# Layer 1 attention: queries and keys projected feature-major, score layout put together by transfers inside SBUF, norms applied to V and in the epilogue

### Which function is being tuned?

```python
h = _layernorm(x) * (1 + ca) + sa          # ca, sa: per batch and feature
q = (h @ Wq.T).reshape(b, t, 16, 16); k = (h @ Wk.T)...; v = (h @ Wv.T)...
q = layer_norm(q * gamma + beta)           # over the 16 features of a head
k = layer_norm(k * gamma + beta)
attn = einsum('bqhd,bkhd->bhqk', q * 16 ** -0.5, k) ** 2, causal
o = einsum('bhqk,bkhd->bqhd', attn, v) / (attn.sum(-1) + 1e-5)
x = x + ga * (o @ Wo.T)
```

### Which lines change?

In layer 1, `project_columns` takes the place of `project`. It transposes all eight normalised tiles of a batch, applies the modulation feature-major, and makes queries and keys as features x tokens in eight units (two halves of the heads, q or k, two halves of the tokens). Their high and low parts go to a staging buffer in the space of PR, and 96 transfers for each batch (16 partitions x 1024 float32 each) copy them from there into Q, KA and KB. The norms leave q and k: the squares are summed per head by small matmuls, the key's inverse mean square scales V's rows and its column of sums, and the query's mean square multiplies the epsilon in the epilogue. Before it, the ring of gathered rows is eight tiles deep instead of two and lies in Q; GpSimd zeroes that part of Q afterwards, and ScalarE zeroes the whole of KA and KB instead of one half of each. The modulation of layer 1's attention is computed for features on partitions. The core of the diff:

```diff
+        sh = ExitStack()
+        sb("BELOW", [P, 3 * (HN // 2) * S + TB * HN * (HD + 1) + 2 * 4 * S], F32, sh)
+        HATS = sb("HATS", [P, 4, D], F32, sh)
+        sh.close()
+        sh = ExitStack()
+        sb("BELOW2", [P, 3 * (HN // 2) * S + TB * HN * (HD + 1) + 4 * S], F32, sh)
+        HTR = sb("HTR", [P, 2, KC, S], F32R, sh)
+        sh.close()
+        HAT = [HATS[:, n, :] for n in range(4)]
+        HTT = [HTR[:, n, :, :] for n in range(2)]
+        HTW = flat[:, 6144:8192].rearrange("p (k c) -> p k c", k=KC)
+        STG = {what: [flat[:, 2048 * a + 1024 * n:2048 * a + 1024 * n + 1024] for n in range(2)]
+               for a, what in enumerate("qk")}
+        SQR = ON[:, :, :].rearrange("p (g a) d -> p g (a d)", g=4)
+        MSQ = MR[:, 0, :].rearrange("p (t w h) -> p t w h", t=TB, w=2)
+        RK = MR[:, 1, :].rearrange("p (t w h) -> p t w h", t=TB, w=2)
...
-        G0 = ON[:, 0:4, :].rearrange("p (a c) d -> p a c d", a=2)
+        G0 = Q[:, 2:6, :].bitcast(F32).rearrange("p h (a c d) -> p (h a) c d", a=2, c=2)
...
+        UNIT_PARTS = [(c, what, h) for c, what in ((0, "q"), (0, "k"), (1, "k"), (1, "q")) for h in range(2)]
...
+        def staging_free(eng, L, b):
+            if L == 0:
+                stk_ka.wait(eng, (L, b, TB - 1, 1))
+                stk_kb.wait(eng, (L, b, TB - 1, 1))
+                return
+            for rows in qk_rows:
+                rows.wait(eng, (L, b))
+            v_mm.wait(eng, (L, b, TB - 1))
...
+            def stacked_rows(L, b, c, what):
+                if b:
+                    st_done.wait(sp, (L, b - 1, "st", NQ - 1, TB - 1, 3))
+                elif what == "q":
+                    sp.wait_ge(q_zero, c + 1)
+                stg_lo.wait(sp, (L, b, c, what, 1))
+                for p in range(4):
+                    for h in range(2):
+                        at, pair = 32 * p + HD * h, 4 * c + p
+                        dst = Q if what == "q" else K[h]
+                        for r, n in ((0, 0), (1, 0), (2, 1)) if what == "q" else ((0, 0), (1, 1), (2, 0)):
+                            sp.dma_start(dst[STK * h + HD * r:STK * h + HD * (r + 1), pair, :].bitcast(F32),
+                                         STG[what][n][at:at + HD, :]).then_inc(qk_rows[pair].sem, 16)
+            for b in range(B):
+                for c, what in ((0, "q"), (0, "k"), (1, "k"), (1, "q")):
+                    stacked_rows(1, b, c, what)
...
-                if t >= 2:
-                    pool.wait_ge(g_used, t - 1)
+                if t >= GDEEP:
+                    pool.wait_ge(g_used, t - GDEEP + 1)
                 for c in range(2):
-                    pool.indirect_dma_start(G0[:, t % 2, c, :], None, slot_mem[:, :],
+                    pool.indirect_dma_start(G0[:, t % GDEEP, c, :], None, slot_mem[:, :],
                                             bass.IndirectOffsetOnAxis(ap=IX[:, c, t:t + 1], axis=0)
-                                            ).then_inc(gathered[t % 2], 16)
+                                            ).then_inc(gathered[t % GDEEP], 16)
+            pool.wait_ge(g_used, T)
+            for c in range(2):
+                pool.memset(Q[:, 4 * c:4 * c + 4, :].bitcast(F32), 0.0).then_inc(q_zero, 1)
             for b in range(B):
-                project(1, b)
                 mask(1, b)
...
+            def project_columns(L, b):
+                if b == 0:
+                    root(("A", L))
+                    w_ready.wait(act, L)
+                    mod_mm.wait(act, 2 * L)
+                else:
+                    pr_done.wait(act, (L, b - 1, TB - 1))
+                stats_ready.wait(act, ("A", L))
+                for t in range(TB):
+                    if t >= 4:
+                        xn_tr.wait(act, (L, b, t - 4))
+                    x_tile = b * TB + t
+                    act.activation(HAT[t % 4], X[:, x_tile, :], ACT.Identity, bias=SM[:, 4, x_tile:x_tile + 1],
+                                   scale=SM[:, 2, x_tile:x_tile + 1]).then_inc(xn_ready.sem, 1)
+                for h in range(2):
+                    for k in range(KC):
+                        cols = slice(512 * h, 512 * h + 512)
+                        ht_raw.wait(act, (L, b, h, k))
+                        act.activation(HTT[0][:, k, cols], HTW[:, k, cols], ACT.Copy).then_inc(htt_hi.sem, 1)
+                for n, (c, what, h) in enumerate(UNIT_PARTS):
+                    u = (L, b, c, what, h)
+                    qk_mm.wait(act, u)
+                    if c:
+                        for pair in range(4):
+                            qk_rows[pair].wait(act, (L, b))
+                    src = PS[:, n % 4, :]
+                    act.activation(STG[what][0][:, 512 * h:512 * h + 512].bitcast(F32R), src, ACT.Identity,
+                                   bias=BC[:, 0:1]).then_inc(stg_hi.sem, 1)
+                    if n >= 4:
+                        sum_mm.wait(act, (L, b) + UNIT_PARTS[n - 4])
+                    act.activation(SQR[:, n % 4, :], src, ACT.Square, bias=BC[:, 0:1]).then_inc(sq_ready.sem, 1)
...
-            def feature_map(b, t):
-                fm_sq.wait(dve, (b, t))
-                link(dve.tensor_reduce(FS[:, 3, :], SQ[t % 2].rearrange("p (h c) -> p h c", c=HD), AX_X, ALU.add))
-                dve.tensor_scalar(FS[:, 0, :], FS[:, 3, :], 1.0 / HD, LN_EPS, ALU.mult, ALU.add).then_inc(fm_in.sem, 1)
-                fm_out.wait(dve, (b, t))
-                link(dve.reciprocal(FS[:, 4, :], FS[:, 1, :]))
-                refine(FS[:, 4, :], FS[:, 0, :], FS[:, 5, :])
-                link(dve.tensor_scalar(FS[:, 4, 0:HN], FS[:, 4, 0:HN], 0.25, None, ALU.mult))
-                dve.tensor_tensor(TQ[t % 2].rearrange("p (h c) -> p h c", c=HD),
-                                  PS[:, 2 + t % 2, :].rearrange("p (h c) -> p h c", c=HD),
-                                  FS[:, 4, :, None].to_broadcast([P, 2 * HN, HD]), ALU.mult).then_inc(q_ready.sem, 1)
+            def project_columns(L, b):
+                if b == 0:
+                    mod_mm.wait(dve, 2 * L)
+                else:
+                    pv_done.wait(dve, (L, b - 1, "pv", NQ - 1, TB - 1))
+                for h in range(2):
+                    cols = slice(512 * h, 512 * h + 512)
+                    xn_tr.wait(dve, (L, b, 4 * h + 3))
+                    for k in range(KC):
+                        dve.tensor_scalar(HTW[:, k, cols], PS[:, (6, 4)[h] + k, :], MODT[:, 1, k, b:b + 1],
+                                          MODT[:, 0, k, b:b + 1], ALU.mult, ALU.add).then_inc(ht_raw.sem, 1)
+                    for k in range(KC):
+                        htt_hi.wait(dve, (L, b, h, k))
+                        dve.tensor_tensor(HTT[1][:, k, cols], HTW[:, k, cols], HTT[0][:, k, cols],
+                                          ALU.subtract).then_inc(htt_lo.sem, 1)
+                for n, (c, what, h) in enumerate(UNIT_PARTS):
+                    u = (L, b, c, what, h)
+                    sq_ready.wait(dve, u)
+                    cols = slice(512 * h, 512 * h + 512)
+                    dve.scalar_tensor_tensor(out=STG[what][1][:, cols].bitcast(F32R), in0=PS[:, n % 4, :], scalar=BC[:, 0:1],
+                                             in1=STG[what][0][:, cols], op0=ALU.add, op1=ALU.subtract).then_inc(stg_lo.sem, 1)
+                sum_mm.wait(dve, (L, b) + UNIT_PARTS[-1])
+                link(dve.tensor_scalar(MSQ, PS[:, 6, 0:2 * TB * HN].rearrange("p (t w h) -> p t w h", t=TB, w=2),
+                                       1.0 / HD, LN_EPS, ALU.mult, ALU.add))
+                link(dve.reciprocal(RK, MSQ))
+                link(dve.tensor_scalar(MSQ, MSQ, Z_EPS * HD, None, ALU.mult))
+                dve.tensor_copy(V[:, :, :, HD:HD + 1].rearrange("p t h a -> p t (h a)"), RK[:, :, 1, :]).then_inc(rk_ready.sem, 1)
+                for t in range(TB):
+                    v_mm.wait(dve, (L, b, t))
+                    dve.tensor_tensor(V[:, t, :, 0:HD], PS[:, (4, 5, 7)[t % 3], 0:D].rearrange("p (h c) -> p h c", h=HN),
+                                      RK[:, t, 1, :, None].to_broadcast([P, HN, HD]), ALU.mult).then_inc(v_ready.sem, 1)
...
-                            link(dve.tensor_scalar(RC[:, 1, :].rearrange("p (t j) -> p t j", t=4), sums, Z_EPS, None, ALU.add))
+                            link(dve.tensor_tensor(RC[:, 1, :].rearrange("p (t j) -> p t j", t=4), sums,
+                                                   MSQ[:, 4 * half:4 * half + 4, 0, 4 * g:4 * g + 4], ALU.add))
...
+                    if n == 2 and b == 0:
+                        for c in range(4):
+                            for k in range(KC):
+                                pe.matmul(PS[:, 3, 256 + 2 * c:258 + 2 * c], w[:, k, c * P:(c + 1) * P], CS[:, 1, k, :],
+                                          start=k == 0, stop=k == KC - 1, skip_group_check=True)
...
+            def project_columns(L, b):
+                w_ready.wait(pe, L)
+                if b:
```

(128 more changed lines are left out.)

### What did one profiled run look like?

One profiled execution on the slowest core, in us unless ns is written; L12 is line 12 of the kernel. 1 busy time (PEld: TensorE's weight loads), 2 busy tenths in 40 slices (PEclk: granted clock), 3 DMA queues, 4 the chain that ended last, 5 costly groups with the idle time before them and its releaser, 6 DMA issues.

```text
span 2217.2 us, 31090 instructions
## 1 busy us (share of the span) xinstructions
PE 1881.3 (85%) x9994; PEld 1393.4 (63%) x9994; DVE 1326.5 (60%) x3190; ACT 671.5 (30%) x1215; POOL 607.0 (27%) x922
## 2 busy tenths in 40 slices
PE   4799878987289999952787788699999999999998
PEld 3554465445278898942544643478878877887886
DVE  7776267654633333356654645676676666667667
ACT  2445543554222222224654555310010011001000
POOL 5212251224636453025333423310101001010100
PEclk8899998998589999975899889799999999999999
DMA  9100000001323331121000000100000000000001
GB/s 363 40 3 2 2 1 2 2 3 64 119 84 113 96 110 52 31 82 40 1 1 1 1 1 1 53 22 26 19 20 29 19 20 19 29 19 20 29 9 38
DMA packets 57370, 87.94 MB, mean 40 GB/s; under 512 B 6548, under 2 KB 40854, under 8 KB 57240
## 3 DMA queue, kind: packets, MB, share of 16 engines
q1 hardware_dynamic: 51000, 61.35, 8.3%
q0 software_dynamic: 6240, 24.91, 3.4%
HBM read 56.74 MB, written 29.49 MB: 39 GB/s over the span
## 4 chain that ended last, share of the span: by engine, by line
PE 71%; DVE 14%; ACT 6%; issue 4%; POOL 3%; DMA 2%; SPq 0%; DVEq 0%; POOLq 0%; ACTq 0%
PE PS L1650 47%; PE PS L1780 6%; PE PS L1767 6%; PE PS L1687 4%; DVE MP L1253 3%; ACT PR L978 2%; PE PS L1738 2%; POOL slot_mem L819 1%; PE PS L1877 1%; DVE AC L1583 1%; ACT KA L950 1%; PE PS L1661 1%; DMA ON<-slot_mem,IX 1%; PE PS L1671 1%; PE PS L1691 1%
## 5 line engine op out<-in xcount | busy, mean ns | idle before, releaser
L1583 DVE SCALAR_TENSOR_TENSOR AC<-PS,WP,AC 128x256 f32<-128x256 f32 x896 | 392.6, 479 | 204.8 <-PE PS L1650 199.6
L1650 PE MATMUL PS<-EH,XH 128*128 128x512 f32 x1024 | 410.1, 400 | 0.3
L1650 PE MATMUL PS<-EH,XL 128*128 128x512 f32 x1024 | 404.6, 395 | 0.0
L1650 PE MATMUL PS<-EL,XH 128*128 128x512 f32 x1024 | 404.4, 395 | 0.0
L978 ACT ACTIVATE PR<-PS 128x1024 f32<-128x1024 f32 (+4 forms) x448 | 269.5, 654 | 235.5 <-PE PS L1767 233.4
L783 POOL TENSOR_SCALAR_AFFINE_SELECT PR<-PR 128x128 f32<-128x128 f32 x512 | 148.2, 294 | 393.4 <-ACT PR L978 321.2
L866 POOL TENSOR_TENSOR EL<-ER,EH 128x1024 fp32r<-128x1024 f32 x32 | 77.4, 2419 | 638.9 <-ACT EH L1075 638.9
L1253 DVE TENSOR_REDUCE MP<-PS 128x1 f32<-128x512 f32 (+3 forms) x384 | 197.8, 552 | 73.9 <-PE PS L1691 49.7
L1650 PEld LDWEIGHTS PS<-EH,XL 128*128 128x128 f32 x1024 | 193.0, 188 | 45.5
L1650 PEld LDWEIGHTS PS<-EH,XH 128*128 128x128 f32 x1024 | 193.1, 189 | 45.3 <-DVE AC L1583 2.0
L1650 PEld LDWEIGHTS PS<-EL,XH 128*128 128x128 f32 x1024 | 193.3, 189 | 42.1
(11 more groups left out here) (289 smaller groups left out, 3013.7 us busy)
## 6 DMA issues: line engine op xcount, KB each, us to landing
slot_mem<-OT SPq DMA_DIRECT2D x68, 256.0 KB, 3.2
ER<-in_ew SPq DMA_DIRECT2D x64, 256.0 KB, 2.9
R<-in_w POOLq DMA_DIRECT2D x12, 896.0 KB, 5.1
RW<-in_w POOLq DMA_DIRECT2D x6, 896.0 KB, 5.6
XT<-slot_mem SPq DMA_DIRECT2D x39, 128.0 KB, 2.1
slot_mem<-YO SPq DMA_DIRECT2D x39, 128.0 KB, 1.7
R<-in_w SPq DMA_DIRECT2D x4, 896.0 KB, 7.0
X<-in_x SPq DMA_DIRECT2D x1, 2048.0 KB, 11.8
```

The source lines that it names most:

```text
L1583: dve.scalar_tensor_tensor(out=acc, in0=PS[:, 2 + t % 4, e * D:(e + 1) * D], scalar=weights[:, t, e:e + 1], in1=acc, op0=ALU.mult, op1=ALU ...
L1650: ins = pe.matmul(out_, a, w, start=first and n == 0, stop=last and n == len(pairs) - 1, skip_group_check=True)
```

### How fast was the old version?

| what | value |
|---|---|
| median of 3 runs | 2217.28 us (2215.57 to 2217.96) |
| the profiled execution's own time | 2218.85 us |
| its span | 2217.2 us |
| PE busy | 1881.3 us (85%) |
| DVE busy | 1326.5 us (60%) |
| ACT busy | 671.5 us (30%) |
| POOL busy | 607.0 us (27%) |
| chain that ended last, by engine | PE 71%, DVE 14%, ACT 6%, issue 4%, POOL 3%, DMA 2% |

### What did the forecast say?

Short dependent steps on several engines were taken to bound the kernel where the change acts. From 2217 us, minus 10 for the combine, plus 12 and 18 for the projections, gave 2237 us, range 2195 to 2262 us.

### Did it help?

The kernel now needs 1.4% more time.

The changed kernel takes 2246.8 us (2244.52 to 2248.57, 4 runs) against 2216.43 us for the kernel before (2215.16 to 2217.96, 4 runs): a ratio of 1.0135 with a 95% interval of 1.012 to 1.0151, so it is about 30 us slower. The forecast was 2237 us, slower, within 2195 to 2262 us.

A forecast was written before the change was run, and what follows sets the result against it.

The forecast's parts named there:

- Direction and place: Whole kernel: slower, chance 0.58; layer 1's transfers lie on the critical path, since the first score evacuation waits for all.
- the reason for the price: Layer 1 projections: each 64 KB transfer reaches only 16 partitions, so 0.50 us each, from 896 KB in 7.0 us.
- The sums of the projections: Layer 1: 16 + 24 + 2 + 3 + 24 + 2 = 71 us for each projection.
- the start: Each layer 1 projection: the first 24 transfers can start 16 us after the statistics.
- the restaging: Each layer 1 projection: staging the second half after 48 transfers have landed takes 3 us.
- the last landing: End of each layer 1 projection: 2 us for the last transfers to land.
- the times of before: Kernel before, layer 1: first projection about 1032 to 1091 us (59 us), second about 1228 to 1281 us (53 us).
- The combine: Expert rows added to the residual before layer 1's projections: VectorE stays the bound, 10 us saved.
- the deeper ring: Combine: a gather ring eight deep removes VectorE's wait, 6.7 us for 12 tiles, nearly 9 us for 16.
- The two attention stretches: Attention after each layer 1 projection: the forecast sum holds no term for a change there.
- The strongest way to the other side: Layer 1 projections: transfers overlap at 363 GB/s, each projection about 41 us, kernel near 2177 us; chance of faster 0.35.

### Why was the prediction right, and where its reason was not?

The main cause: the kernel is slower because 192 transfers inside SBUF are issued one after the other from a single queue, at 0.63 us each, 121 us in all, and the attention of each batch waits for the last of them. With two thirds of these transfers left out (and with them two thirds of the score layout), the kernel took 2169.0 us; with half of them moved to ScalarE's queue and nothing else changed, it took 2215.1 us, instead of 2246.8 us for the change and 2216.4 us for the kernel before.

- Direction and place were right. The prediction put the transfers on the critical path, because the second half is staged in the same buffer, and because the first score evacuation waits for all of them. The trace of the changed kernel shows both waits on ScalarE: 60.0 and 56.3 us in total over the two batches.
- The step that failed is the reason for the price. It said that a transfer reaches only 16 partitions and so moves slowly, and took 0.50 us from 896 KB in 7.0 us. It treated the price as one of bytes. With 32 KB instead of 64 KB in each transfer the distance stayed 0.63 us and the kernel took 2242.5 us; with the same 64 KB over 128 partitions an issue took 601 ns. The price is one for each issue, 0.59 us and 0.04 us between two, and it is there from the second issue on a queue that was idle, so it is no backlog.
- The Trainium skill, page SBUF — State Buffer, section "Door 1: The DMA port swizzle", lists 104 GB/s for transfers that reach 16 partitions. The rate here was 104 GB/s too, yet by coincidence (64 KB every 0.63 us), as the two runs just named show. With half of the transfers on a second queue the sum was 166 to 170 GB/s, so in this case transfers of 16 partitions together passed the page's figure for one.
- The sums of the projections: 71 us each was forecast, and 82.0 and 80.0 us were measured, since 96 times 0.13 us (12 us) was missing. In the first projection the 48 issues of each half took 31.6 and 30.2 us where 24 us were forecast; the start (13.1 us from the first transposes to the first issue, for 16 us), the restaging (3.2 us for 3 us) and the last landing (2.0 us for 2 us) were nearly right. But the times of before were also set too low, at 59 and 53 us, read from the dips of the windows; up to the first score evacuation they were 63.5 and 68.4 us. So the growth came out at 18.5 and 11.5 us, 30.0 in all, as forecast in sum though not one by one (12 and 18): two errors that cancelled, which is luck.
- The combine, the addition of the gathered rows ahead of the first projection: 10 us were forecast, and the first transposes start 10.4 us earlier. The forecast counted nearly 9 us for the deeper ring, and that was right: with a ring of two tiles in the changed kernel, 8.6 of the 9.8 us between the first and the last tile came back, and 6.7 us of the time (2253.5 us). The rest of the 10.4 us is partly luck. The combine started 3.8 us earlier than in the kernel before (971.4 us for 975.2 us), but in the other five runs of the changed kernel and its variants, whose work up to there is the same, it started anywhere from 972.7 to 981.3 us. And behind the last tile 3.2 us were lost again, about as much as the zeroing described below seems to cost.
- The two attention stretches were taken as unchanged, and they grew by 3.6 and 4.0 us. This is most of what lies between the forecast of 2237 us and the 2246.8 us measured. The granted clock fits it in part. Two windows of the changed kernel and one of the kernel before, each about the 10 us from a first score evacuation on (busy PE, PEld, DVE, ACT, POOL; PEclk; DMA share; GB/s):

```profile
1105.00:1115.00 10.00, 7.40 (x26) 3.16 (x26) 4.63 (x4) 5.61 (x6) 2.22 (x8) 0.50 0.01 2
1308.00:1318.00 10.00, 7.82 (x26) 3.15 (x26) 4.63 (x4) 5.60 (x6) 2.24 (x8) 0.50 0.00 1
```

```profile
1097.00:1107.00 10.00, 8.44 (x38) 4.81 (x36) 4.63 (x4) 6.22 (x8) 2.26 (x8) 0.82 0.01 2
```

  TensorE does the scores at its low level of 1.2 GHz (0.50), after 15 us in which it waited for ScalarE and so for the transfers, and does 26 matmuls where it did 38. With two thirds of the transfers left out, TensorE has no such wait, and the same two windows are:

```profile
1073.40:1083.40 10.00, 8.57 (x36) 3.34 (x34) 4.63 (x4) 5.94 (x7) 2.24 (x8) 0.83 0.01 2
1236.50:1246.50 10.00, 8.37 (x49) 3.78 (x52) 5.20 (x5) 7.54 (x9) 2.83 (x10) 1.00 0.01 3
```

  There the second stretch takes 931.5 us, so its growth (932.1 to 936.1 us) is gone; the first takes 121.3 us, and 2.3 us of its growth (119.0 to 122.6 us) stay. The waits and the lower clock behind them thus fit the second stretch, as argued from one trace each, and what lengthened the first is mostly open.
- The strongest way to the other side that the prediction named, transfers that overlap at 363 GB/s and 2177 us, did not come (its terms add up to 40 us for a projection, where it says about 41). What it saw in the design was there, though: with a third of the transfers left the new projection took 45.1 and 41.9 us, 18 and 27 us less than the old one.

### What carries over to other kernels?

Count the issues of a queue as well as its bytes: many transfers from one engine cost their number times the issue time, here 0.63 us, and halving the bytes saved only 4 us of 2247 us. A steady distance from the start of a burst on, a landing time that does not grow, and DMA engines that are partly idle (62% busy here) pointed to the queue's issue as the limit; the run with half of the bytes tested it. Fewer transfers, or a second queue, then helped, the second queue until the DMA engines were full. Before a layout is put together by transfers, ask which wait takes the last of them, and what that wait costs with all issues in a row.

### What did the runs show of the hardware that was not expected?

- The issue of a transfer inside SBUF takes longer than one between SBUF and DRAM from the same queue: 589 ns for 16 rows of 4 KB and 601 ns for 128 rows of 512 B, where the 128 KB stores of the result took a median of 332 ns in the changed kernel. Why is open; neither the size of the transfer nor the number of its rows makes it.
- The Trainium skill, page DMA: Bandwidth & Descriptors, section "Issuing engines are not separate DMA queues", says that issuing from several engines saves only the time of issue, which is "usually small relative to the DMA itself". The first half agrees with the run that moved half of the transfers to ScalarE's queue. The second misleads here: an issue took 0.59 of the 2.3 us to landing, but landings overlapped and issues did not, so that time was the limit, and a second engine saved 32 us.
- Two VectorE instructions on only 16 elements a partition, in the chain of the statistics, took 1.97 and 2.49 us, where their like took 0.17 us in the kernel before. GpSimd was filling Q with zeros at the same time, the whole of it in two fills and not only the ring's part. From the timeline of the changed kernel, 1012 to 1021 us:

```profile
1012.13 6.99 POOL L925 MEMSET Q<- 128x4096 f32 x2 [6.79 <-DVE GT L1641]
1013.70 1.97 DVE L1294 TENSOR_SCALAR SM<-MV 128x16 f32<-128x16 f32 x1
...
1016.25 0.17 DVE L1283 TENSOR_TENSOR SM<-SM 128x16 f32<-128x16 f32 x1
1016.45 0.18 DVE L1284 TENSOR_TENSOR SM<-SM 128x16 f32<-128x16 f32 x1
1016.66 2.49 DVE L1285 TENSOR_SCALAR SM<-SM 128x16 f32<-128x16 f32 x1
```

  The first of them ends with the first fill, at 1015.7 us, the second with the second fill, at 1019.1 us, and the transposes wait for work of VectorE that stands behind this chain. So the zeroing that the change gave to GpSimd seems to have cost about 4 us on the critical path. The other five runs of the changed kernel and its variants show the same 1.97 and 2.49 us beside the fills, also the one with a ring of two tiles, where the fills start at 1022.6 us. The Trainium skill, page SBUF — State Buffer, section "SBUF: two separate sides", tells of a port pair that VectorE and GpSimd share as an exclusive lock, which VectorE's two-port modes need, and which instructions with two SBUF inputs contend for only against a GpSimd operation that reads SBUF. The trace agrees with such a lock: beside a fill, which reads nothing, the two scalar instructions were held, and the two-tensor ones between them took 0.17 and 0.18 us. No run moved the zeroing away, so its price on the whole time is not shown.
